# Decoder products with masked condition columns in place of a row buffer and a reshape, and new orders on the engines

**Profiler page.** One profiled execution on the slowest core, in us unless ns is written; L12 is line 12 of the kernel. 1 busy time (PEld: TensorE's weight loads), 2 busy tenths in 40 slices (PEclk: granted clock), 3 DMA queues, 4 the chain that ended last, 5 costly groups with the idle time before them and its releaser, 6 DMA issues.

```text
span 149.1 us, 1930 instructions; the slowest of 8 cores (142.4 to 149.1 us)
## 1 busy us (share of the span) xinstructions
PE 126.9 (85%) x650; PEld 81.9 (55%) x650; DVE 88.2 (59%) x153; ACT 55.9 (38%) x87; POOL 61.6 (41%) x74
## 2 busy tenths in 40 slices
PE   5702999997999999999689995799999959999940
PEld 3302578446355754845564473578547347888830
DVE  6115998299250100009969968996657463457893
ACT  3011710753254321062343339187639422434100
POOL 4000580052041132019157588278341599802551
PEclk9975589999999999999959999999999986999995
DMA  4899999999999999973799999999950000000033
GB/s 122 132 232 313 340 362 316 344 324 336 339 335 340 349 339 342 295 254 128 236 312 273 301 302 350 320 347 334 336 230 3 0 0 2 0 4 0 25 130 126
DMA packets 8321, 34.18 MB, mean 229 GB/s; under 512 B 1604, under 2 KB 2124, under 8 KB 7544
## 3 DMA queue, kind: packets, MB, share of 16 engines
q1 hardware_dynamic: 7196, 31.66, 65.7%
q0 software_dynamic: 576, 2.10, 4.5%
q10 hardware_dynamic: 540, 0.31, 0.7%
HBM read 32.93 MB, written 1.05 MB: 228 GB/s over the span
## 4 chain that ended last, share of the span: by engine, by line
PE 46%; DVE 22%; DMA 13%; issue 6%; POOL 4%; SPq 3%; ACT 3%; DVEq 1%; POOLq 0%; ACTq 0%
PE bank L605 13%; DMA cstb<-in_cstb 8%; DMA tab<-in_tab 6%; PE bank L678 5%; PE bank L628 3%; PE bank L648 3%; PE bank L649 3%; PE bank L647 3%; SPq L274 3%; PE bank L636 2%; PE bank L742 2%; DVE x L1317 2%; PE bank L795 2%; DVE Uop L1190 2%; PE bank L871 2%
## 5 line engine op out<-in xcount | busy, mean ns | idle before, releaser
L1000 POOL TENSOR_TENSOR ops<-tt,ops 128x512 fp32r<-128x512 f32 x8 | 13.5, 1685 | 40.9 <-ACT ops L421 40.9
L678 PE MATMUL bank<-ring,csta 128*32 128x480 f32 x128 | 14.9, 573 | 0.0
L605 PE MATMUL bank<-W,xop 128*128 128x512 f32 x48 | 12.4, 407 | 1.8 <-DVE W L1282 1.8
L647 PE MATMUL bank<-W,ops 128*128 128x512 f32 x32 | 12.9, 403 | 0.0
L1187 DVE TENSOR_TENSOR Ust<-Uf,cstb 128x120 f32<-128x120 f32 x4 | 3.1, 775 | 16.5 <-DMA cstb<-in_cstb 16.5
L648 PE MATMUL bank<-W,ops 128*128 128x512 f32 x32 | 12.5, 391 | 0.0
L649 PE MATMUL bank<-W,ops 128*128 128x512 f32 x32 | 12.5, 390 | 0.0
L605 PE MATMUL bank<-W,zop 128*128 128x512 f32 (+1 forms) x60 | 12.0, 350 | 0.0
L636 PE MATMUL bank<-OHr,tabr 128*128 128x512 f32 x8 | 4.6, 606 | 8.3 <-DVE tabr L1091 7.4
L628 PE MATMUL bank<-hidT 128*128 128x384 f32 x16 | 10.1, 792 | 1.5 <-POOL hidT L952 1.5
L605 PEld LDWEIGHTS bank<-W,xop 128*128 128x128 f32 x48 | 8.8, 188 | 4.6 <-DVE W L1282 2.2
(11 more groups left out here) (164 smaller groups left out, 259.8 us busy)
## 6 DMA issues: line engine op xcount, KB each, us to landing
ring<-in_W_dec SPq DMA_DIRECT2D x15, 960.0 KB, 13.5
mnr<-in_mnr SPq DMA_DIRECT2D x4, 768.0 KB, 7.6
xT<-in_xT SPq DMA_DIRECT2D x2, 512.0 KB, 7.5
raw<-in_W1T SPq DMA_DIRECT2D x2, 512.0 KB, 10.1
raw<-in_W1S SPq DMA_DIRECT2D x1, 1024.0 KB, 14.0
x<-in_x SPq DMA_DIRECT2D x4, 256.0 KB, 12.5
ring<-in_W1H SPq DMA_DIRECT2D x1, 1024.0 KB, 20.8
ring<-in_mlp_W SPq DMA_DIRECT2D x1, 1024.0 KB, 23.1
```

Source lines behind the costliest of these rows:

```text
L605: last = nc.tensor.matmul(dst[:, :], op(a, c), w[:, b, c, :], start=start and n == 0, stop=stop and n == len(order) - 1)
L647: nc.tensor.matmul(TS[t][:, :], part_of[HI], W1[:, blk, HI, c, :], start=(u == 0), stop=False)
L678: last = nc.tensor.matmul(UB[m % 2][c * Q:(c + 1) * Q, 0:BANK], cond[:, k, :], piece(j)[:, c, :], start=(k == 0), stop=(k == 1))
L1000: nc.gpsimd.tensor_tensor(ops[:, u % 4, LO, :], tt[:, u % 2, :], ops[:, u % 4, HI, :].bitcast(F32), ALU.subtract).then_inc(op_lo, 1)
```

**Starting point.**

| | us |
|---|---|
| median of 3 executions (lowest to highest) | 151.5 (150.72 to 159.88) |
| the profiled execution, its own time | 150.84 |
| span of its slowest core, core 1 | 149.1 |
| spans of the eight cores | 142.4 to 149.1 |

**Task.**

```python
U = (mu @ W_dec + b_dec).reshape(B, 512 + 1, 30)      # mu: 256 values for each batch
param = einsum('bik,kj->bij', U, V)
x = x + einsum('bsd,bde->bse', x, param[:, :-1]) + param[:, -1][:, None]

h = ln(ln(x, pw_g[path], pw_b[path]), cp_g[comp], cp_b[comp])
t, s = ln(x, tm_g[comp], tm_b[comp]), ln(x, ms_g[scale], ms_b[scale])
m, n, r = (x + mlp_ln(state)[:, None] for each of three state vectors)
w = softmax(aw)
cat = concat([w[0] * h, w[1] * t, w[2] * m, w[3] * n, w[4] * r, w[5] * s])   # 3072 features
x = x + ln(silu(cat @ int_W1 + b1) @ int_W2 + b2, g, b)
```

**Patch.**

- The condition is multiplied with 0/1 patterns into `cond_own`: for each k and each of eight groups g a 128x32 block in which only the four columns of group g are the condition. A piece is now 16 products of 128x32 by 128x120, which accumulate in one PSUM bank over two blocks m.
- `factor(c)` multiplies the bank with 0/1 columns (`own_seg`), sums the four segments, adds the bias, and splits. Ur, Uf, their copies and DMAs are gone; bdec comes with the first table, csta.
- lop, and the first MLP weights (mlp1_w), have memory of their own instead of a part of mnr's and a slot of the ring; mlp1_w shares lop's.
- xop's split waits for fewer units; the loads after the pieces, and the calls of each engine, have a new order. All four wx_low are VectorE's, where two were GpSimd's. The last two pieces come after the first half of the class rows for VB, and the second half of those after three quarters of the embedding.

```diff
 BANK = P * RANK // MPIECES
 SLOTS = 6
 UNITS = 2 * KC
-MNR_ORDER = (0, 3, 1, 2)
+MNR_ORDER = (1, 2, 0, 3)
+OWN = 4
+GROUPS = Q // OWN
+WIDE = OWN * RANK
...
+A_SEG = A_OFF + 3 * KC * QUADS
+A_BDEC = A_SEG + OWN
+A_END = A_BDEC + KC * RANK
...
-        lop = sb_at(at_mnr + 3 * ROW, "lop", [P, 3, 2, KC, P], F32R)
...
-        at_ur = cursor[0]
-        Ur = sb("Ur", [P, P * RANK])
-        h01 = sb_at(at_ur, "h01", [P, 2, D])
+        at_h01 = cursor[0]
+        h01 = sb("h01", [P, 2, D])
+        cond_own = sb_at(at_h01, "cond_own", [P, 2, GROUPS, Q])
+        group_of = sb_at(at_h01 + ROW, "group_of", [P, GROUPS, Q])
         h = [h01[:, 0, :], h01[:, 1, :], h23[:, 0, :], h23[:, 1, :]]
-        VW = sb_at(at_ur + 3 * ROW, "VW", [P, D], F32R)
-        part = sb_at(at_ur + 4 * ROW, "part", [P, D])
-        Uf = sb("Uf", [P, KC, RANK])
+        at_mlp1 = cursor[0]
+        mlp1_w = sb("mlp1_w", [P, M, D])
+        pw2 = sb("pw2", [P, 2 * D])
+        cursor[0] += ROW
+        lop = sb_at(at_mlp1, "lop", [P, 3, 2, KC, P], F32R)
+        VW = sb_at(at_mlp1 + ROW, "VW", [P, D], F32R)
+        part = sb_at(at_mlp1 + 2 * ROW, "part", [P, D])
+        picked = sb("picked", [P, WIDE])
+        Uh = sb("Uh", [P, RANK])
         at_x0 = cursor[0]
...
+        own_seg = csta[:, A_SEG:A_BDEC]
+        bdec = csta[:, A_BDEC:A_END].rearrange("p (c r) -> p c r", r=RANK)
...
+                if c == KC - 1:
+                    sp.wait_ge(op_used, UNITS)
+                load(sp, mnr_in[c], (mnr[:, c, :, :], d["mnr"][c]))
...
+            def load_mlp_first():
+                wait_job(sp, "VB")
+                load(sp, mlp1_in, (mlp1_w[:, :, :], d["mlp_W1"]))
...
-            load(sp, cstb_in, (cstb[:, :], d["cstb"]))
-            load(sp, V_in, (Vraw[Q:3 * Q, :], d["V"][Q:3 * Q]), (idxp[:, :], d["idxp"]))
-            sp.wait_ge(lop_lo, 1)
-            sp.wait_ge(op_used, UNITS)
-            load(sp, mnr_in[MNR_ORDER[0]], (mnr[:, MNR_ORDER[0], :, :], d["mnr"][MNR_ORDER[0]]))
...
-            load(sp, mlp2_in[1], (mlp2_at[1][:, :, :], d["mlp_W2"][1]))
-            sp.wait_ge(r1, 2)
-            load(sp, ring_in[BLK_W2], (staged(BLK_W2), d["W2"]))
-            wait_job(sp, "CP3")
-            load(sp, b2_in, (b2_raw[:, :], d["int_b2"]))
-            load(sp, rows_in, (bebc[:, :], d["int_be"].to_broadcast([P, D])), (gbc[:, :], d["int_g"].to_broadcast([P, D])))
+            load_v()
+            load_x(0)
+            load_mnr(0)
+            load_x(1)
+            load_mnr(1)
+            load_mnr(2)
+            load_mnr(3)
+            load_x(3)
+            load_x(2)
+            load_block_h()
+            load_mlp_first()
+            load_mlp_rows()
+            load_late_tables()
+            load_mlp_second(2)
+            load_mlp_second(0)
...
-            def evacuate(m):
-                act.wait_ge(dec_used, 2 * (m + 1))
-                nc.scalar.activation(Ur[:, m * BANK:(m + 1) * BANK], UB[m % 2][:, 0:BANK], ACT.Copy).then_inc(u_row, 1)
...
-                act.wait_ge(dec_used, PIECES)
+                act.wait_ge(dec_used, PIECES - 2)
...
-                if m == MPIECES - 2:
-                    act.wait_ge(op_used, UNITS)
-                    nc.scalar.activation(xop[:, HI, :, :], xT[:, :, :], ACT.Copy).then_inc(xop_hi, 1)
...
+                if m == 5:
+                    act.wait_ge(op_used, UNITS - 2)
+                    nc.scalar.activation(xop[:, HI, :, :], xT[:, :, :], ACT.Copy).then_inc(xop_hi, 1)
+            nc.scalar.activation(silu_warm[:, :], mhalf[:, :], ACT.Silu, bias=0.0)
...
-            def decode(j):
...
+            def decode(j, only=None):
 
                 m, k = divmod(j, 2)
-                if k == 0 and m >= 2:
-                    pe.wait_ge(u_row, m - 1)
-                for n, chunks in enumerate(piece_parts(j)):
+                c, half = divmod(m, MPIECES // KC)
+                if j == 0:
+                    pe.wait_ge(cond_ready, 2)
+                if k == 0 and half == 0 and c >= 2:
+                    pe.wait_ge(u_picked, c - 1)
+                for n, quads in enumerate(piece_parts(j)):
+                    if only is not None and n != only:
+                        continue
                     if n == 0:
                         pe.wait_ge(ring_in[j % SLOTS], 16 * (j // SLOTS + 1))
                     else:
                         pe.wait_ge(dec_end_in, 16)
-                    for c in range(KC)[chunks]:
-                        last = nc.tensor.matmul(UB[m % 2][c * Q:(c + 1) * Q, 0:BANK], cond[:, k, :], piece(j)[:, c, :],
-                                                start=(k == 0), stop=(k == 1))
-                last.then_inc(dec_used, 1)
+                    for g in range(GROUPS // 2):
+                        for q in range(QUADS)[quads]:
+                            last = nc.tensor.matmul(UB[c % 2][q * Q:(q + 1) * Q, 0:WIDE],
+                                                    cond_own[:, k, half * GROUPS // 2 + g, :],
+                                                    piece(j)[:, q, g * WIDE:(g + 1) * WIDE],
+                                                    start=(half == 0 and k == 0 and g == 0),
+                                                    stop=(half == 1 and k == 1 and g == GROUPS // 2 - 1))
+                if only != 0:
+                    last.then_inc(dec_used, 1)
...
-            for m in range(MPIECES):
+            for m in range(MPIECES - 1):
...
-                if m == 5:
-                    VB = claim("VB")
-                    class_rows_b(0)
-            class_rows_b(1)
...
-                pe.wait_ge(xop_lo, half + 1)
+                pe.wait_ge(u_picked, KC - 1 + half)
+                pe.wait_ge(xop_lo, 2)
                 for c in chunks:
                     pe.wait_ge(ust_ready, c + 1)
...
-                for half in range(2):
-                    embed(half, chunks)
+            class_rows_b(0)
+            decode(PIECES - 2)
+            decode(PIECES - 1, 0)
+            decode(PIECES - 1, 1)
+            embed(0, range(KC - 1))
+            embed(1, range(KC - 1))
+            embed(0, range(KC - 1, KC))
+            class_rows_b(1)
             expand(0)
+            embed(1, range(KC - 1, KC))
+            expand(1)
+            expand(2)
+            expand(3)
             class_terms(0)
-            expand(1)
             class_terms(1)
-            expand(2)
+            x_product(0, MNR_ORDER[:2])
+            x_product(0, MNR_ORDER[2:3])
+            x_product(2)
+            x_product(3)
             class_terms(2)
-            expand(3)
             class_terms(3)
-            for chunks in (MNR_ORDER[:2], MNR_ORDER[2:]):
-                for t in range(2):
-                    x_product(t, chunks)
+            x_product(1, MNR_ORDER[:2])
+            x_product(1, MNR_ORDER[2:3])
             mlp_first()
-            x_product(2)
             h_transposed(0)
+            x_product(1, MNR_ORDER[3:])
+            x_product(0, MNR_ORDER[3:])
+            h_transposed(1)
+            first_h_product()
             hidden_transposed()
-            x_product(3)
-            first_h_product()
-            h_transposed(1)
+            h_product(1, range(KC))
...
+            nc.gpsimd.memset(group_of[:, :, :], 0.0).then_inc(zeroed, 1)
+            pool.wait_ge(zeroed, 7)
+            for g in range(GROUPS):
+                nc.gpsimd.memset(group_of[:, g, g * OWN:(g + 1) * OWN], 1.0).then_inc(zeroed, 1)
...
-            def wx_low(c):
-                pool.wait_ge(wx_hi[c], 1)
-                nc.gpsimd.tensor_tensor(W1[:, X, LO, c, :], wx[:, c, :], W1[:, X, HI, c, :].bitcast(F32),
-                                        ALU.subtract).then_inc(wx_lo[c], 1)
...
             pool.wait_ge(xop_hi, 1)
             for half in range(2):
-                at = columns(half)
-                nc.gpsimd.tensor_tensor(xop[:, LO, :, at], xT[:, :, at], xop[:, HI, :, at].bitcast(F32),
+                pool.wait_ge(op_used, UNITS - 1 + half)
+                at = slice(half * KC // 2, (half + 1) * KC // 2)
+                nc.gpsimd.tensor_tensor(xop[:, LO, at, :], xT[:, at, :], xop[:, HI, at, :].bitcast(F32),
                                         ALU.subtract).then_inc(xop_lo, 1)
...
-            wx_low(MNR_ORDER[0])
-            wx_low(MNR_ORDER[1])
...
+            def own_columns():
+
+                v.wait_ge(zeroed, 7 + GROUPS)
+                for k in range(2):
+                    nc.vector.tensor_scalar(cond_own[:, k, :, :], group_of[:, :, :], cond[:, k, 0:1], None,
+                                            ALU.mult).then_inc(cond_ready, 1)
+
+            def factor(c):
+
+                v.wait_ge(dec_used, PIECES // KC * (c + 1))
+                nc.vector.tensor_tensor(picked[:, :].rearrange("p (s r) -> p s r", r=RANK),
+                                        UB[c % 2][:, 0:WIDE].rearrange("p (s r) -> p s r", r=RANK),
+                                        own_seg.unsqueeze(2).broadcast_to([P, OWN, RANK]),
```

(192 more changed lines are left out.)

217 lines of the change are left out of this document (91 added, 126 removed).

**Effect.** The kernel now needs 1.8% more time.

| | before | after |
|---|---|---|
| median of 4 executions each, us | 154.56 (150.72 to 159.88) | 153.74 (153.49 to 154.21) |
| the profiled execution, its own time | 150.84 | 153.75 |
| span of its slowest core | 149.1 | 151.9 |
| mean span of the eight cores | 146.5 | 148.7 |

The ratio after to before is 1.0178, 95% interval 1.0116 to 1.0239.

What follows compares the result with a forecast made beforehand. It took TensorE, nearly without a break from about 35 us to the last decode, then the waits before the embedding, as the path: 150.8 - 4 + 1.9 - 1.5, about 0.5 us more from the filled hole, 146.7 us, range 143 to 150.5.

Steps and rivals of the forecast that it cites:

- the new orders should win 1 to 2 us of TensorE's waits there: Behind the embedding, around 85 to 100 us: new call orders shorten TensorE's waits by 1 to 2 us, 1.5 in the sum.
- the front's gain of 4 us: Around the decoder's end: the embedding ends at 71.5 to 72 us, not 76.3, a gain of about 4 us.
- the risk I had named first: Decoder: four times as many products, of 120 columns, cost 3.8 us, total 152 us; slower by over 2% got 0.08.
- The bias wait: Decoder's end: the bias table landed at 66.87 us, holding back every VectorE factor; after the change it is there from the start.
- xop is split early: Before the embedding: xop, whose low half was ready only at 71.4 us, is split about 7 us earlier.
- the 2.4 I put in: Behind the last decode: one multiplication and one reduction at 0.7 us each and three small operations, together about 2.4 us.
- The gap in the DMA engines' work: DMA queue, 0.47 busy from 67 to 73.4 us, loses its hole, for about 0.5 us more gain.
- I had it unchanged: Decoder: TensorE's work up to the last decode stays the same, so that it still ends near 68 us.
- the 0.5 us I had put in: Kernel start: the wider first table and the masked columns add some 0.5 us.

**Why the prediction was wrong.**

The forecast was 146.7 us, faster by 3%, in a range of 143 to 150.5. The kernel takes 153.7 us, with a ratio to before of 1.018 (1.0116 to 1.0239).

**Main cause.** The new orders start the chain of the three small MLPs late. TensorE issued their first layer at 96.6 us in the mean of the cores, where before it was 92.9 us, although its x products had started 3.1 us earlier. The chain runs from there through a norm, a low-rank product of 24 matmuls and several copies to the low-rank terms, which every hidden tile needs. TensorE's calls had no other work at that place, so that it stood idle for 2.5 us on every core ahead of the low-rank product, between 114 and 122 us, and the mean end moved by 2.2 us. With this chain alone moved forward in the calls and loads, and all else of the change kept, the kernel takes what it took before: ratio 1.0015 (0.9924 to 1.0106), and the mean span falls from 148.7 to 145.8 us. With every order and load behind the embedding as before, and the new decoder kept, it takes 150.5 and 151.5 us beside 150.7 to 151.9 us for before. Giving TensorE twelve later products to do in the idle time, with the chain left late, took 154.4 and 155.0 us: filling the idle time alone won nothing.

**Two costs made the late chain dearer.** The small VectorE operation that completes LM, an operand of the low-rank product, 12 columns wide, now fell beside a split on GpSimd and took 2.12 us on all eight cores; before, and with the chain early again, it took 0.18 us on all eight. These 1.9 us are most of TensorE's 2.5 us of idle time there. And the 24 matmuls of the low-rank product, behind that idle time, took 4.1 to 5.4 us on seven of the eight cores, where before and with the chain early they took 2.78 us on all eight. No run took either cost away and left the chain late with all else equal, so their shares of the loss are not shown.

**The step that failed** was "the new orders should win 1 to 2 us of TensorE's waits there", 1.5 us of the sum. I had read the new order of the x products and loads, and not followed the longest chain that begins in the middle of them. From the first x product to the first low-rank term, before takes 40.3 us and after 45.4 in the mean of the cores, 5.1 us more. With the new decoder and the old orders behind the embedding it is 42.0 us: so the orders and loads lost 3.4 us of this where 1 to 2 us were to be won, and 1.7 us of the front's lead go in the old order too. The sum had carried the front's gain of 4 us to the end whole.

**A second cause, about 1 us in the mean of the cores.** The load of x tile 2 was moved behind the last mnr block. VectorE's next call needed it, and the last split of wx is the call behind that one; VectorE waited for this load for 1.8 to 2.8 us on five cores. On the slowest core TensorE was idle for 2.67 us and ran the 15 products behind at a clock of 0.6 to 0.7: 6.54 us where another core took 3.70. With that load moved up the kernel took 151.2 and 152.5 us, which is most of the loss of the slowest core, though in the mean of the cores it is half (148.7 to 147.7 us, with 146.5 for before). The two causes overlap: the late load also delays the MLPs' first layer by 1 us, and with the MLP chain early the moved load gave nothing more (ratio 1.0026 beside 1.0015). But in the traced execution with the early chain and the load left late, VectorE waited for the load for no more than 1.3 us, so how the loss divides between the two is not settled; that the orders and loads behind the embedding carry it is.

**What held.** The four times as many products of the masked columns cost next to nothing: for two pieces of the weights 64 of them take 1.78 us, where 16 took 1.79, and over all 16 pieces the profile counts 15.8 to 16.4 us on the eight cores, where before it counts 14.9 to 16.6. So the risk I had named first, that these products cost 3.8 us in the decoder, did not come about, and the kernel was slower for another reason. The bias wait is gone, xop is split early, and the last factor needs 1.6 us, less than the 2.4 I put in: the multiplication takes 0.28 and the sum 0.37 us, as they have 120 columns and not the 512 of the rows I took them from. The gap in the DMA engines' work is closed.

**What was mis-sized.** The decoder ends 1.2 us later in the mean of the cores (67.9 us for 66.7), where I had it unchanged; 0.9 us of this is there at the decoder's first product (25.4 us for 24.5), so the start cost more than the 0.5 us I had put in, in these two executions, and core 1 waits 0.82 us for the last piece. The lead at the first product with V is 2.0 us, not 4. And I took one core, the slowest, whose decoder ended at 67.95 us, for all eight.

**Still open.** With the chain early, and the load of x tile 2 late, the lead is 3.4 us at the first x product and 0.9 us at the first low-rank term, and none at the end beside the executions of before of the same series (mean span 146.2 us for 145.8). TensorE waits in between, at 90 to 104 us, on six of the eight cores for more than 1 us, each time until VectorE's work on h is done. The chain of one core passes through the load of W1H, the weights of the h block, which landed at 92.6 us; whether the loads or the work on h takes the lead was not tried. So a faster decoder has not been seen to shorten this kernel in any order that was run.

**What to carry to other kernels.**

When the calls of in-order engines are put in a new order, list the longest chain of small steps between engines and see where each kernel starts it: filler work placed ahead of it won nothing here, and was missing behind it. A lead in the front is worth only what the next shared wait lets through, so carry it in the sum as far as the last stage before calling it a gain. Take the price of an operation from a row of its own width, and the path from several cores.

**What the hardware showed.**

A short VectorE instruction can last until the GpSimd instruction that began before it ends. Core 6 of the changed kernel, then core 1 of before, timeline:

```profile
119.50 4.66 POOL L1103 TENSOR_TENSOR W<-ring,W 128x1024 fp32r<-128x1024 f32 x2 [1.23 <-ACT W L571]
...
119.76 2.12 DVE L1470 TENSOR_TENSOR LM<-vecT,gains_w 128x12 f32<-128x12 f32 x1
...
121.94 4.14 PE L888 MATMUL bank<-mnr,LM 128*32 128x512 f32 x24 [2.54 <-DVE LM L1470]
```

```profile
115.50 0.18 DVE L1359 TENSOR_TENSOR LM<-vecT,gains_w 128x12 f32<-128x12 f32 x1
...
115.98 2.78 PE L811 MATMUL bank<-mnr,LM 128*32 128x512 f32 x24
```

LM ends at 121.88 us, and the first of the two GpSimd splits at about 119.50 + 4.66 / 2 = 121.8 us. The same is seen in before at 66.6 to 71.5 us: the first Ust and the first Uop of the factors took 2.27 and 2.29 us beside the split of xop (core 1), and 0.28 and 0.23 us after it. So VectorE's factors lost 4 us there to this collision, which I had not read, and the change took it away by moving the two apart. How much of the embedding's wait that was isn't shown, as the embedding also needs the low half of xop, complete only at 71.4 us.

```profile
66.87 2.27 DVE L1187 TENSOR_TENSOR Ust<-Uf,cstb 128x120 f32<-128x120 f32 x1 [16.45 <-DMA cstb<-in_cstb]
...
69.17 2.29 DVE L1190 CAST Uop<-Ust 128x128 fp32r<-128x128 f32 x1
...
71.71 0.28 DVE L1187 TENSOR_TENSOR Ust<-Uf,cstb 128x120 f32<-128x120 f32 x1
...
72.02 0.23 DVE L1190 CAST Uop<-Ust 128x128 fp32r<-128x128 f32 x1
```

The Trainium skill, SBUF — State Buffer, section "Who interferes with whom", says that an instruction of VectorE with two SBUF inputs contends with one of GpSimd that reads SBUF, and that the one issued second is blocked; the trace agrees, with 2.12 us for LM where it is 0.18 us alone.

The products of 128x32 by 128x120 cost TensorE the same for each column as those of 480 columns: 1.78 us for 64 and 1.79 us for 16, where they run without a wait.

Idle time of TensorE costs more than itself on some cores, and not on others. The 15 x products behind the wait for x tile 2 were preceded by 2.67 us of idle time on core 6 and took 6.54 us, at a granted clock of 0.60 from 90 to 95 us, between the levels of 1.2 and 2.4 GHz; on cores 2 and 7, behind 1.85 and 2.39 us, they took 5.30 us. On core 5, behind 2.22 us, they took 3.72 us at a granted clock of 1.00, as on core 1, which had waited only 0.29 us (3.70 us). What makes the difference between these cores is not shown.
